# A 16-batch attention and expert block: batch loops written out, maxima two quads ahead, batch ends spread over the next batch

## The chip, the cores and the metric

The kernel runs on one core of one Trainium2 chip. The metric is the device time of one execution, in microseconds; of several runs the median counts. The core has five engines with queues of their own: PE (matrix products), DVE (reductions and elementwise work), ACT (activations), POOL (elementwise work, and DMAs whose addresses come from a table) and SP (issues the other DMAs). Each engine takes its instructions strictly in their written order and waits on semaphores.

## The reference, cut to what matters

```python
xn = layernorm(x)                              # x: 16 batches x 512 tokens x 128
qkv = (xn @ Wqkv.T + bqkv)                     # 16 heads of 8
attn = softmax(q k^T / sqrt(8))                # 16 x 16 heads x 512 x 512
a = (attn @ v) @ Wo.T + bo
gate = softmax(xn @ gate_w + gate_b)           # 8 experts, the 2 largest are kept
e = gelu(gelu(xn @ w1 + b1) @ w2 + b2) @ w3 + b3
out = x + a + sum over the 2 kept experts of gate * e
```

## The kernel before, in words

**Attention.** Each of the 16 batches (`b`) has 16 units (`UNITS`). A unit is one group of four heads (a quad) against one chunk of 128 keys. PE makes four score matmuls of 512 columns (L875) in two halves, ACT turns each half of 1024 columns into exps (L662), and one unit later PE multiplies them with v (`pv_unit`, L701; four matmuls that run side by side, recorded as eight). q and k are split into three bf16 parts by POOL (`split`, L447 to L454), written to DRAM as stacked rows by SP (`write_rows`, L311) and read back, a quad at a time, into `qstack` and `kstack` (`read_rows`, L323).

**Maxima.** The exps need the row maximum of the scores beforehand. So every batch computes its scores a second time the other way round: 64 matmuls (`max_tiles`, L689) and 64 DVE reductions (L939). In batch `b` these are the 64 tiles for batch `b + 1`, spread over 15 units, into three PSUM banks in turn. When all 64 are there, DVE splits them in three bf16 parts (`split_max`, L945 to L952), PE turns them (`max_turn`, L718), DVE copies them, and SP sends them through DRAM into `qstack`.

**Batch ends.** Between two batches stands a list of steps (`AUX`, in expert batches `AUX_MOE`): the turned maxima, the last `pv_unit`, q, k and v of a later batch (`xq_turn`, `q_proj`, `k_proj`, `v_proj`), the attention output (`out0` to `out3`, L742), `att_turn` and the output projection `wo` (L750).

**Experts.** All tokens are scattered to 72 slot tiles of 256 rows: POOL issues two indirect DMAs for each of 64 token tiles (`scatter`, L518), at units that `scatter_unit` gives: 3 to 62 of the whole program. Batches 4 to 9 (`MOE0` to `MOE1`) each have 12 slot tiles worked off after their units (`slot_turn`, `up`, `mid`, `down`). From batch 10 on POOL gathers the results (L528) and DVE adds them up (`combine`, L1081).

**Run-up.** Before the first exp stand the layer norm, q and k of batches 0 to 2, the gate, all 64 maxima of batch 0, the choice of experts (`route`) and their places (`place_experts` on DVE, L1040 to L1063). SP also clears `slot_rows` with 18 DMAs (L295) in pieces between the row writes and reads.

**Order and loops.** Two hardware loops, one over batches 0 to 3 and one over 4 to 9, hold two batches in each turn; batches 10 to 15 are written out. POOL alone has batches 0 to 3 written out too.

## Time and profile before

| | |
|---|---|
| three runs, us | 1304.06, 1311.71 (median), 1317.55 |
| profiled execution, us | 1310.96 |
| its span, first to last instruction, us | 1308.8 |
| mean granted TensorE clock | 0.944 of full |
| busy, us | PE 1197.6, DVE 868.3, ACT 725.9, POOL 424.3 |
| first exp starts at, us | 123.09 |
| first exp of batches 1, 4 and 10, us | 184.60, 351.56, 969.79 |
| first exp of batch 15 and end, us | 1262.25, 1308.80 |

Clock 1.00 in a window is TensorE's full rate of 2.4 GHz, 0.50 is 1.2 GHz. A busy figure is a sum over the program; what a change is worth in a stage is read from that stage's own windows and waits.

### The profile page before, as it was taken

What the parts mean: (1) busy time and instruction counts of PE and PEld (TensorE: products, weight loads), DVE (VectorE), ACT (ScalarE), POOL (GpSimd) and SP (SyncE); (2) the same over time, 40 slices, a digit from 0 to 9 for tenths busy, and PEclk for the clock granted to TensorE, in tenths of its full rate; (3) what the DMA queues carried; (4) which work ended last, traced back from release to release, by engine and by line L of the source; (5) the groups of instructions that cost most, each with busy time, mean ns of one, the idle gap of its engine ahead of it and who ended that gap; (6) DMA issues with size and microseconds to landing.
All of it is one profiled execution on the core that took longest, in us unless ns stands there. A gap on an engine that the chain in (4) does not pass through costs nothing.

```text
span 1308.8 us, 21323 instructions
## 1 busy us (share of the span) xinstructions
PE 1197.6 (92%) x6561; PEld 565.1 (43%) x6562; DVE 868.3 (66%) x1746; ACT 725.9 (55%) x971; POOL 424.3 (32%) x444
## 2 busy tenths in 40 slices
PE   3385999899999999999999999999999999989987
PEld 2121233333327737725935833862862332323232
DVE  5998879688793493275285248258259889868941
ACT  2111657567675575466476446457456656645666
POOL 5614777757502002002002000200225655633520
PEclk9665999999999999989999969999999999979999
DMA  6890236635374564553573661654654545253110
GB/s 245 263 303 28 71 91 197 182 91 183 91 213 150 168 178 141 167 172 88 182 226 80 190 207 40 189 178 129 182 181 106 176 109 180 83 174 89 50 44 9
DMA packets 137212, 190.59 MB, mean 146 GB/s; under 512 B 13536, under 2 KB 107488, under 8 KB 137056
## 3 DMA queue, kind: packets, MB, share of 16 engines
q1 hardware_dynamic: 128912, 172.46, 43.5%
q0 software_dynamic: 8192, 16.79, 4.3%
q8 instruction: 55, 0.90, 0.3%
q14 instruction: 53, 0.43, 0.1%
HBM read 111.87 MB, written 73.92 MB: 142 GB/s over the span
## 4 chain that ended last, share of the span: by engine, by line
PE 69%; DVE 18%; issue 4%; DMA 3%; POOL 3%; ACT 2%; SPq 1%; DVEq 0%; POOLq 0%; ACTq 0%
PE psV L701 15%; PE psS L875 13%; DVE mx L939 10%; PE psM L689 10%; PE psS L779 10%; PE psS L789 5%; PE psS L769 5%; PE psX L689 5%; DVE w_e L1081 2%; DVE xn L932 2%; PE psS L761 1%; DMA stack_rows<-parts 1%; ACT probs L662 1%; DMA out<-w_e 1%; PE psS L742 1%
## 5 line engine op out<-in xcount | busy, mean ns | idle before, releaser
L662 ACT ACTIVATE probs<-psS 128x1024 f32<-128x1024 f32 x512 | 496.6, 1022 | 251.5 <-PE psS L875 251.3
L939 DVE TENSOR_REDUCE mx<-psM 128x1 f32<-128x512 f32 x688 | 449.7, 683 | 63.0 <-PE psM L689 59.0
L875 PE MATMUL psS<-qstack,kstack 75*128 75x512 bf16 x1024 | 314.3, 393 | 12.4 <-issue 5.6
L701 PE MATMUL psV<-probs,v_s 128*32 128x512 f32 x2048 | 282.4, 624 | 0.6 <-ACT probs L662 0.6
L689 PE MATMUL psM<-kstack,qstack 72*128 72x512 bf16 x688 | 264.4, 406 | 18.6 <-DVE mx L939 17.7
L939 DVE TENSOR_REDUCE mx<-psX 128x1 f32<-128x512 f32 x336 | 229.4, 683 | 18.7 <-PE psX L689 17.2
L616 ACT ACTIVATE h<-psS,w_e 128x256 f32<-128x256 f32 x288 | 120.9, 471 | 152.5 <-PE psS L779 150.8
L528 POOL DMA_INDIRECT w_e<-slot_outs,slots x128 | 122.0, 953 | 157.7 <-ACT probs L662 79.0
L689 PEld LDWEIGHTS psM<-kstack,qstack 72*128 72x128 bf16 x688 | 62.2, 99 | 245.3 <-DVE mx L939 190.4
L875 PEld LDWEIGHTS psS<-qstack,kstack 75*128 75x128 bf16 x1024 | 99.4, 101 | 136.3 <-ACT probs L662 23.2
L689 PE MATMUL psX<-kstack,qstack 72*128 72x512 bf16 x336 | 135.7, 404 | 9.7 <-DVE mx L939 9.5
L985 DVE COPY xT<-psS 128x256 f32<-128x256 f32 x72 | 30.6, 425 | 164.8 <-PE psS L761 164.8
L518 POOL DMA_INDIRECT slot_rows<-xn,slots x128 | 123.4, 964 | 40.0 <-issue 33.4
L779 PE MATMUL psS<-h,w_e 128*128 128x256 f32 x576 | 136.2, 379 | 0.0
L535 POOL TENSOR_TENSOR xres<-xres,bo_s 128x512 f32<-128x512 f32 x16 | 20.5, 1281 | 288.1 <-DMA xres<-in_x 287.9
L447 POOL TENSOR_SCALAR parts<-qk_f 128x512 bf16<-128x512 f32 x28 | 17.4, 621 | 288.3 <-ACT qk_f L603 242.4
L779 PEld LDWEIGHTS psS<-h,w_e 128*128 128x128 f32 x576 | 104.2, 190 | 14.2 <-ACT h L616 3.0
L701 PEld LDWEIGHTS psV<-probs,v_s 128*32 128x32 f32 x2048 | 41.0, 109 | 99.1 <-issue 86.4
L789 PE MATMUL psS<-w_e,h 128*128 128x128 f32 x576 | 80.3, 282 | 0.2
L689 PEld LDWEIGHTS psX<-kstack,qstack 72*128 72x128 bf16 x336 | 33.3, 99 | 106.3 <-DVE mx L939 83.2
L769 PE MATMUL psS<-xT,w_e 128*128 128x256 f32 x288 | 74.3, 380 | 0.0
L789 PEld LDWEIGHTS psS<-w_e,h 128*128 128x128 f32 x576 | 69.8, 191 | 4.4 <-ACT h L616 1.4
(148 smaller groups left out, 834.4 us busy)
## 6 DMA issues: line engine op xcount, KB each, us to landing
w_e<-in_wall SPq DMA_DIRECT2D x72, 578.0 KB, 4.0
stack_rows<-parts SPq DMA_DIRECT2D x84, 384.0 KB
qstack<-stack_rows SPq DMA_DIRECT2D x64, 288.0 KB
kstack<-stack_rows SPq DMA_DIRECT2D x64, 288.0 KB
slot_rows<-h SPq DMA_DIRECT2D x18, 512.0 KB, 9.9
xs<-slot_rows SPq DMA_DIRECT2D x72, 128.0 KB, 3.7
slot_outs<-ys SPq DMA_DIRECT2D x72, 128.0 KB, 3.8
stack_rows<-probs SPq DMA_DIRECT2D x12, 384.0 KB
```

What stands on the lines that cost most here:

```text
L518: pool.indirect_dma_start(out=xs_d, out_offset=bass.IndirectOffsetOnAxis(ap=slots[:, k, t:t + 1], axis=0), in_=xn[:, t, :], in_offset=None ...
L528: pool.indirect_dma_start(out=gathered[g % 2][:, CH * k + c, :], out_offset=None, in_=ys_d, in_offset=bass.IndirectOffsetOnAxis(ap=slots[: ...
L616: act.activation(dst[:, c, :], psS[:, bank, c * SLOT:(c + 1) * SLOT], ACT.Gelu, bias=w_e[t % WBUFS][:, at + c:at + c + 1]).then_inc(done, 1)
L662: act.activation(probs[:, u % CH, 2 * half:2 * half + 2, :], psS[:, 2 * half:2 * half + 2, :], ACT.Exp, scale=SCALE).then_inc(s_exp, 1)
L689: pe.matmul(max_banks[i % 3], qstack[par][0:STACK, h, c * P:(c + 1) * P], kstack[par][0:STACK, h, :], start=True, stop=True).then_inc(s_mx ...
L701: mm = pe.matmul(psV[32 * j:32 * (j + 1), :], v_s[par][:, kc, 9 * h:9 * h + 32], probs[:, u % CH, j, :], start=(kc == 0), stop=(kc == CH - 1),
L769: mm = pe.matmul(psS[:, 0, c * SLOT:(c + 1) * SLOT], w[:, c * P:(c + 1) * P], xT[t % 2][:, :], start=True, stop=True)
L779: mm = pe.matmul(psS[:, 1, c * SLOT:(c + 1) * SLOT], w[:, at:at + P], h1[:, k, :], start=(k == 0), stop=(k == 1))
L789: mm = pe.matmul(psS[:, 3, c * P:(c + 1) * P], h2[:, k, c * P:(c + 1) * P], w[:, at:at + D], start=(k == 0), stop=(k == 1))
L875: mm = pe.matmul(psS[:, j, :], kstack[par][0:SROWS, h, kc * P:(kc + 1) * P], qstack[par][0:SROWS, h, :], start=True, stop=True)
L939: dve.reduce_max(mx[:, c, h:h + 1], max_banks[(CH * h + c) % 3], AX.X).then_inc(s_mx, 1)
L985: dve.tensor_copy(xT[t % 2][:, :], psS[:, 2, 0:SLOT]).then_inc(s_xT, 1)
```

## The change

1. Every engine's batches are written out; the two loops are gone.
2. A ring of three PSUM banks (two `psM`, one `psX`) holds maxima and all end-of-batch results. `RING` lists all uses in PE's order; a use waits until the use three places earlier has been emptied (`ring_free`).
3. Maxima run two quads ahead of the exps (`AHEAD_QUADS`) instead of a batch ahead: four tiles in every unit. They are split and turned for each quad (`mturn`, 64 times instead of 16), ACT copies them instead of DVE, and SP sends them straight to `qstack` with four small DMAs (`max_rows`), without DRAM.
4. The end-of-batch steps of batch `b - 1` and the projections of batch `b + 2` stand in units of batch `b` (`aux_of`). The expert stage holds expert steps alone.
5. The run-up has q, k, v of two batches and 32 maxima. Three quarters of the normalising goes to POOL; `route`, `place_experts` and the ranks go into batch 0, POOL's `place` behind its `split` of batch 0. All 18 clears stand behind the second row read.
6. The scatters start at unit 20 instead of 3 and end at unit 61; `split` stands at unit 12, `write_rows` at unit 14.

```diff
-        GATES_FIRST = 11
-        MAX_UNITS = 15
+        GATES_FIRST = 5
...
+        def max_quad(b, u):
+
+            quad = QUADS * b + u // CH + AHEAD_QUADS
+            return quad if quad < QUADS * NB else None
+
+        def wo_unit(b):
+            return 13 if b < MOE0 else 6
+
+        def aux_of(b, u):
+
+            steps = []
+            quad = QUADS * b + u // CH + 1
+            if u % CH == 0 and AHEAD_QUADS <= quad < QUADS * NB:
+                steps.append(("mturn", quad))
+            if u in (1, 2) and b:
+                steps += [("out", CH * (b - 1) + 2 * (u - 1) + c) for c in range(2)]
+            if u == 5 and b:
+                steps.append(("att", b - 1))
+            if b and u == wo_unit(b - 1):
+                steps.append(("wo", b - 1))
+            if has_proj(b) and u in (7, 9, 10, 11):
+                steps.append(({7: "xq", 9: "q", 10: "k", 11: "v"}[u], b + 2))
+            if b == 0 and u == 8:
+                steps += [("rank", 0), ("rank", 1)]
+            return steps
...
-        def scatter_unit(t):
-            return 3 + t * 12 // 16 if t < UNITS else UNITS - 1 + (t - UNITS) * 47 // 48
+        def scatter_unit(t):
+            return 20 + t * 42 // TILES
...
+            def max_rows(quad):
+
+                sp.wait_ge(s_mT, quad + 1)
+                for j in range(QUAD):
+                    sp.dma_start(qstack[quad // QUADS % 2][STACK:SROWS, QUAD * (quad % QUADS) + j, :],
+                                 mT[quad % 2][SPLITS * j:SPLITS * (j + 1), :]).then_inc(s_mrow[quad % 2], 16)
...
+            for g in range(2):
+                write_rows(g, first_parts[g])
+                sp.wait_ge(s_rows, ROWS * (g + 1))
+                sp.wait_ge(s_ones, 2 * (g + 1))
+                for q in range(QUADS):
+                    read_rows(g, q)
+            sp.wait_ge(s_zset, 1)
+            clear(0, 18)
+            for quad in range(AHEAD_QUADS):
+                max_rows(quad)
...
+            def body(b):
+                for u in range(UNITS):
+                    for kind, quad in aux_of(b, u):
+                        if kind == "mturn":
+                            max_rows(quad)
+                    if u == 1 and 1 <= b < NB - 1:
+                        sp.wait_ge(s_rows, ROWS * (b + 2))
...
+                    if u == 14 and has_proj(b):
+                        write_rows(b + 2)
...
+                    if u == 12 and has_proj(b):
+                        split(b + 2)
+                    if u == 15 and b == 0:
+                        place()
...
+                    if kc == 0:
+                        pe.wait_ge(s_mrow[quad % 2], MROW * (quad // 2 + 1))
```

POOL, from batch 1's `split` to batch 2's, before (L518 is a scatter DMA, two for each token tile; L535 the bias on `xres`; L447 to L454 the first half of a `split`):

```order
L518 DMA slot_rows<-xn,slots 18432x128 x18
L535 TENSOR_TENSOR xres<-xres,bo_s 128x512
L518 DMA slot_rows<-xn,slots 18432x128 x14
L447 TENSOR_SCALAR parts<-qk_f 128x512
L449 TENSOR_TENSOR qk_r<-qk_f,parts 128x512
L452 TENSOR_SCALAR parts<-qk_r 128x512
L454 TENSOR_TENSOR parts<-qk_r,parts 128x512
```

and the same place in the changed kernel (L497 the scatter DMA, L517 the bias, L413 to L420 the split):

```order
L497 DMA slot_rows<-xn,slots 18432x128 x10
L517 TENSOR_TENSOR xres<-xres,bo_s 128x512
L497 DMA slot_rows<-xn,slots 18432x128 x40
L413 TENSOR_SCALAR parts<-qk_f 128x512
L415 TENSOR_TENSOR qk_r<-qk_f,parts 128x512
L418 TENSOR_SCALAR parts<-qk_r 128x512
L420 TENSOR_TENSOR parts<-qk_r,parts 128x512
```

Between two splits stand 50 scatter DMAs instead of 32.

SP around the end of a batch, before (the maxima go out ahead of the last quad's rows; the row write of L311 comes last):

```order
L330 DMA max_rows<-mT 48x512
L335 DMA qstack<-max_rows 3x8192
L398 REGISTER_ALU
L323 DMA qstack<-stack_rows 72x4x512
L323 DMA kstack<-stack_rows 72x4x512
L317 REGISTER_ALU
L319 ISA
L319 DMA turned_rows<-xqT 128x512
L301 REGISTER_ALU
L306 ISA
L311 DMA stack_rows<-parts 128x3x512
L311 DMA stack_rows<-parts 384x1x512
```

and in the changed kernel, from batch 3 to batch 4 (L304 is the row write of `write_rows`, which waits for POOL's split; L318 the maxima of a quad; L310 the row reads):

```order
L304 DMA stack_rows<-parts 128x3x512
L304 DMA stack_rows<-parts 384x1x512
L318 DMA qstack1<-mT1 3x512 x4
L310 DMA qstack0<-stack_rows 72x4x512
L310 DMA kstack0<-stack_rows 72x4x512
```

The maxima of the second quad of the next batch now stand behind the row write in SP's queue.

PE at the end of a batch, before (the attention output, q and v of later batches, the turned attention, k, `wo`, and the loop's branch):

```order
L742 MATMUL psS<-ident_s,ot 128x128 x16
L721 REGISTER_ALU
L722 REGISTER_ALU
L723 MATMUL psM<-xqT,wq_s 128x512
L730 MATMUL psM<-wv_s,xvT 128x128 x4
L678 MATMUL psV<-ident_s,att 128x128 x4
L725 MATMUL psX<-xqT,wk_s 128x512
L750 MATMUL psV<-wo_s,attT 128x128 x4
L261 REGISTER_ALU
L261 COMPARE_AND_BRANCH
```

and two units of the changed kernel (L849 scores, L688 maxima, L700 `pv_unit`; between L700 and the next maxima stand the turned maxima L714 in the first unit and q's projection L721 in the second):

```order
L849 MATMUL psS<-qstack,kstack 128x512 x2
L688 MATMUL psM<-kstack,qstack 128x512
L700 MATMUL psV<-probs,v_s 32x512 x4
L714 MATMUL psM<-ident_b,mparts 12x128 x4
L688 MATMUL psX<-kstack,qstack 128x512
L688 MATMUL psM<-kstack,qstack 128x512
L849 MATMUL psS<-qstack,kstack 128x512 x2
L688 MATMUL psM<-kstack,qstack 128x512
L849 MATMUL psS<-qstack,kstack 128x512 x2
L688 MATMUL psX<-kstack,qstack 128x512
L700 MATMUL psV<-probs,v_s 32x512 x4
L721 MATMUL psM<-xqT,wq_s 128x512
```

The steps of the batch end stand one or two at a time inside units, between maxima that use the same banks.

## Rows read from the trace of the kernel before

**Rows 1.** The page's first part: busy time and share of the span.

```profile
PE 1197.6 (92%) x6561; PEld 565.1 (43%) x6562; DVE 868.3 (66%) x1746; ACT 725.9 (55%) x971; POOL 424.3 (32%) x444
```

**Rows 2.** Windows: stretch, its length, busy time (instructions) by engine, clock, DMA, GB/s.

```profile
297.34:351.56 54.22, 53.25 (x308) 19.26 (x307) 44.71 (x81) 37.11 (x41) 35.89 (x39) 1.00 0.46 142
351.56:450.73 99.17, 97.87 (x567) 59.08 (x564) 54.49 (x103) 58.17 (x91) 12.63 (x14) 1.00 0.53 162
123.09:184.60 61.51, 56.70 (x305) 19.71 (x304) 48.83 (x90) 36.10 (x40) 49.02 (x56) 0.90 0.28 81
184.60:362.36 177.76, 170.53 (x970) 60.51 (x969) 143.13 (x254) 116.53 (x130) 122.51 (x129) 0.99 0.47 144
362.36:969.79 607.43, 596.03 (x3352) 356.79 (x3350) 320.19 (x603) 342.59 (x532) 50.28 (x54) 0.97 0.53 158
969.79:1262.25 292.46, 274.00 (x1505) 93.76 (x1505) 248.35 (x507) 175.63 (x194) 149.92 (x157) 0.96 0.42 123
```

**Rows 3.** The chain in order of time, one unit of batch 0: start, length, what.

```profile
136.62 1.00 PE psV L701 x8
137.62 0.32 PE psM L689
...
138.16 0.43 PE psS L875 x2
```

**Rows 4.** Timeline of PE at the end of batch 3.

```profile
342.41 0.38 PE L718 MATMUL psX<-ident_b,mparts 128*48 128x128 bf16 x4 [0.84 <-DVE mparts L952]
...
344.51 1.97 PE L742 MATMUL psS<-ident_s,ot 128*128 128x128 f32 x16
...
350.35 0.60 PE L875 MATMUL psS<-qstack,kstack 75*128 75x512 bf16 x2
```

**Rows 5.** Chain and window at turns of the expert loop.

```profile
549.42 2.90 issue
...
760.10:784.00 23.90, 23.90 (x71) 5.84 (x69) 12.58 (x19) 10.24 (x10) 1.26 (x1) 0.50 0.81 251
```

**Rows 6.** Timeline of POOL in batch 3: two scatter DMAs, first and last piece of a split.

```profile
337.18 0.96 POOL L518 DMA_INDIRECT slot_rows<-xn,slots  x1 [0.30 <-issue]
338.44 0.96 POOL L518 DMA_INDIRECT slot_rows<-xn,slots  x1 [0.31 <-issue]
...
348.32 0.62 POOL L447 TENSOR_SCALAR parts<-qk_f 128x512 bf16<-128x512 f32 x1 [8.93 <-issue]
...
355.22 1.16 POOL L454 TENSOR_TENSOR parts<-qk_r,parts 128x512 bf16<-128x512 f32 x1
```

**Rows 7.** Chain, batch 11: last split piece, then the row write's landing, then `out`.

```profile
1029.15 1.16 POOL parts L454
...
1034.21 5.99 DMA stack_rows<-parts
...
1040.21 4.92 DMA out<-w_e
```

**Rows 8.** Run-up: the page's sixth part, SP's timeline, and two windows.

```profile
slot_rows<-h SPq DMA_DIRECT2D x18, 512.0 KB, 9.9
...
62.69 0.32 SPq L323 DMA_DIRECT2D qstack<-stack_rows  x1
...
60.00:70.00 10.00, 8.45 (x48) 3.82 (x47) 8.13 (x30) 3.73 (x7) 0.00 (x0) 0.81 0.68 169
80.00:90.00 10.00, 8.82 (x20) 2.40 (x19) 9.24 (x19) 2.51 (x3) 2.20 (x3) 0.50 1.05 382
```

**Rows 9.** DVE: chain with four maxima, timeline with a maxima split, chain of `place_experts`.

```profile
1012.50 2.40 DVE mx L939 x4
...
395.47 0.20 DVE L945 TENSOR_SCALAR mparts<-mx 128x64 bf16<-128x64 f32 x1
...
118.38 1.08 DVE xT L1040
...
127.80 0.06 DVE etile L1063
```

More of the change, by code:

```diff
@@ new lines, in build_block_kernel @@
+        LAST = [("out", CH * (NB - 1) + c) for c in range(CH)] + [("att", NB - 1), ("wo", NB - 1)]
+        FIRST = [("xq", 0), ("xq", 1)] + [(kind, g) for g in range(2) for kind in ("q", "k", "v")]
+        FIRST_MAX = [("max", n) for n in range(AHEAD_QUADS * UNITS)]
+        FIRST_TURN = [("mturn", quad) for quad in range(AHEAD_QUADS)]
+        RING = FIRST + FIRST_MAX + FIRST_TURN
+        for b in range(NB):
+            for u in range(UNITS):
+                RING += max_of(b, u)[0:2] + aux_of(b, u) + max_of(b, u)[2:4]
@@ L473, in route @@
             def route():
-                w, tmp = w_gate, wide[1]
+                w = w_gate
                 pool.wait_ge(s_gdve, 1)
@@ new lines, in take_quad, with expert @@
+            def take_quad(quad):
+                act.wait_ge(s_pvu, CH * (quad + 1))
+                if quad >= QUADS:
+                    act.wait_ge(s_outt, CH * (quad // QUADS))
+                act.activation(ot[:, quad % QUADS, :], psV[:, :], ACT.Copy).then_inc(s_ot, 1)
+            def expert(kind, t, b):
+                n = PER * (b - MOE0) + t
+                mm, done, bank, dst, at = (s_h1m, s_h1, 0, h1, BIAT) if kind == "up" else \
+                    (s_h2m, s_h2, 1, h2, BIAT + 2)
+                act.wait_ge(mm, n + 1)
+                for c in range(2):
+                    act.activation(dst[:, c, :], psS[:, bank, c * SLOT:(c + 1) * SLOT], ACT.Gelu,
+                                   bias=w_e[t % WBUFS][:, at + c:at + c + 1]).then_inc(done, 1)
@@ L671, in _ @@
-            batches(act, body)
+                    if u % CH == 0 and now and not (u == 0 and pv_in_tail(b - 1)):
+                        take_quad(now // CH - 1)
+                    for kind, n in aux_of(b, u):
+                        aux(kind, n)
+                    if b == 0 and u == 1:
+                        act.wait_ge(s_gshift, 1)
+                        act.activation(ex, shifted, ACT.Exp).then_inc(s_gexp, 1)
+                if pv_in_tail(b):
+                    take_quad(QUADS * (b + 1) - 1)
@@ L674, in _ @@
+                if is_moe(b):
+                    expert("up", 0, b)
+                    for t in range(PER):
+                        expert("mid", t, b)
+                        if t + 1 < PER:
+                            expert("up", t + 1, b)
+            for b in range(NB):
+                body(b)
+            for kind, n in LAST:
+                aux(kind, n)
         @block.tensor
@@ L846, in _ @@
+            for kind, n in FIRST_TURN:
+                aux(kind, n)
             pe.wait_ge(s_lread, NB // 4)
             pe.wait_ge(s_cst, 1)
[L848 to L856 removed]
@@ L873, in body @@
+                        if u == 0 and half == 1 and b and is_moe(b - 1):
+                            pe.wait_ge(s_y, AHEAD + PER * (b - MOE0))
                         for j in range(2 * half, 2 * half + 2):
@@ L1130, in _ @@
-            batches(dve, body)
-            combine(NB - 1)
+                statistics(i)
+            for i in range(1, LN_GROUPS):
+                invert(i, lambda ins: ins.then_inc(s_rstd, 1))
+            for h in range(AHEAD_QUADS * QUAD):
+                for c in range(CH):
+                    max_tile(CH * h + c)
+                if h % QUAD == QUAD - 1:
+                    split_max(h // QUAD)
+                for g in range(GATES_FIRST + 2 * h, GATES_FIRST + 2 * h + 2):
+                    if g % 4 == 1 and 4 < g <= NB + 1:
+                        read_logits(g // 4 - 1)
@@ new lines, in _, with body @@
+            dve.wait_ge(s_ones, 5)
+            def body(b):
+                for u in range(UNITS):
+                    tiles = [n for _, n in max_of(b, u)]
+                    for n in tiles[0:2]:
+                        max_tile(n)
+                    for kind, n in aux_of(b, u):
+                        aux(kind, n)
+                    for n in tiles[2:4]:
+                        max_tile(n)
+                    if tiles and u % CH == CH - 1:
+                        split_max(max_quad(b, u))
+                    for g, n in combine_steps(UNITS * b + u):
+                        combine(g, n, n + 2)
+                    if b == 0 and u < 6:
+                        route(u)
+                    if b == 0 and u == 9:
+                        place_experts()
+                if is_moe(b):
+                    expert("slot_turn", 0, b)
+                    expert("slot_turn", 1, b)
+                    for t in range(PER):
+                        if t + 2 < PER:
+                            expert("slot_turn", t + 2, b)
+                        expert("down", t, b)
@@ L1135 @@
+            for b in range(NB):
+                body(b)
+            for kind, n in LAST:
+                aux(kind, n)
+            for g in range(NB):
+                if g == NB - 1 or combine_unit(g) + CH > UNITS * NB:
+                    combine(g)
 def kernel(**inputs):
```

762 lines of the change are left out of this document (317 added, 445 removed).

## The prediction

> **What bounds the kernel now.** The page comes first: PE is busy 92% of the span, DVE 66% [rows 1]. The windows then show where the other 8% are. In a plain batch PE is busy 53.25 of 54.22 us and in an expert batch 97.87 of 99.17 [rows 2]: one idle microsecond per batch, the batch end included. The chain of one unit agrees: it stays on PE, 1.00 us for the product with v, 0.32 for the first maximum after it, 0.43 for two scores, so 0.22 for any other matmul [rows 3]. A unit with four maxima is 1.00 + 0.32 + 3 × 0.22 + 2 × 0.43 = 2.84 us of PE. So a step moved from the batch end into a unit still costs its PE time. What can be won lies elsewhere: in the run-up (first exp at 123.1 us), in the loop turns, and in the batches after 10, where PE is busy 274.0 of 292.5 us.
>
> The question I asked next: who else is near its limit in a stage? In batches 1 to 4 it is POOL. One scatter DMA takes 0.96 us and the next starts 1.26 us after it, so a token tile takes 2.53 us; a split takes from 348.32 to 356.38, 8.06 us [rows 6]. Before, a batch of 54 us has 16 tiles and a split, 48.5 us. That fits, barely.
>
> **Loops written out.** At a turn PE's queue issues nothing for 2.90 us, and after the turn at 757 us the clock is 0.50 (1.2 GHz instead of 2.4) for 23.9 us [rows 5]. Priced by the whole stage: the time from unit 4 of batch 4 to batch 10 is 607.43 us; six undisturbed expert batches less the 10.8 us already gone are 6 × 99.17 − 10.8 = 584.2. The turns cost **23.2 us** there, and all of it goes.
>
> **Run-up, −24 us.** The first exps need the maxima's rows in `qstack`, and SP sends them behind the second row read and all 18 clears. Before, that read is issued at 62.7 us; two clears and a transfer are no longer ahead of it, 3.7 us less, so 59. It moves 8 × 288 KB at the 169 GB/s of the window 60 to 70, 14 us: 73. The clears are 18 × 512 KB at 382 GB/s, 1.37 us each [rows 8]: 24.7 us, to 98; then the maxima: first exp at **99 us instead of 123**. Bounds: 82 if the small transfers needn't wait for the clears (an estimate of when 32 maxima are reduced, 0.60 us each [rows 9], with the third normalised group at about 62), 104 if the reads take longer.
>
> **Batch 0, +7.5 us.** It takes over the routing and `place_experts`, which holds DVE for 9.5 us [rows 9]. Sixteen units at 2.84 are 45.4; the first two at half clock after the idle run-up +5.7; DVE's routing some 4; `place_experts` 9; turned maxima, ranks and projections 5: 69 us against 61.5 [rows 2]. Bounds +2 and +14.
>
> **Batches 1 to 3, +34 us.** This is the step that decides. POOL works in order, and the split of batch `b + 2` at unit 12 stands behind all scatters due by then. Scatters now come at 64 tiles in 42 units, 1.52 × 2.53 = 3.85 us of POOL per unit, and a unit takes 2.84 plus its share of the batch end, some 3.4. POOL falls behind from unit 20 on. SP waits for the split at unit 14 in `write_rows`; behind that wait stand the maxima of the next batch's second quad, and PE waits for these at unit 4. Unit 20 begins 13.8 us into batch 1 (4 × 2.84, a turn 0.4, four outputs 1.8, 0.2). POOL then needs 63 tiles × 2.53 = 159.4, three splits × 8.3 with their gaps = 25, two biases 2.8: the split of batch 5 ends 187.2 us later. From a split's end (1030.31) to its rows' landing (1040.2) it is 9.9 us [rows 7], and the maxima land about 1 behind: 11. So unit 4 of batch 4 starts no sooner than 13.8 + 187.2 + 11 = 212 us after batch 1's first exp, against 177.8 now [rows 2]: **+34.2**. It shows as two waits. The one at unit 4 of batch 3: 39 tiles, two splits and a bias are 116.5 us, so at 13.8 + 116.5 + 11 = 141 us against 123 without it, 18 us; the rest at unit 4 of batch 4. At unit 4 of batch 2 it is just met. Idle PE starts again at half clock, as at the loop's turn; of 23.9 us at half rate up to 12 are lost, I take **+7** behind the last wait (0 to 12); behind the first one it is hidden in POOL's time.
>
> I take the maxima to land behind the rows: `out`, issued behind the rows in the trace, lands 4.92 us after them [rows 7]. The Trainium skill ("DMA: Bandwidth & Descriptors", section "Queues, rings and completion order") says that completion on one issuing engine's queue is not first in, first out: a small DMA on few engines may be complete while a wide one ahead of it isn't. By that rule the maxima could overtake the rows by up to those 6 us, and the time would be 1340 instead of 1346. That a small transfer overtakes a wide one no run here shows; `out` came behind, and I go by it.
>
> **Expert batches, +4 us each.** PE's work grows by three more turns, 3 × 0.38 = 1.1 [rows 4]. DVE's four split operations of about 0.2 us [rows 9] now stand in each quad between reductions; with three banks a maximum waits some 0.3 us, 4 × 0.3 + 0.4 for the outputs = 1.6. And at the stage's start the v, q and k steps filled PE while the first rows turned and the first gelu ran; without them some 1.3 us. Sum 4, bounds 1.1 (PE's work alone) and 6. Six batches: **+24**, which eats the 23.2 of the loop turns: +1.
>
> **Batches 10 to 14, −2.5 us.** A batch end in PE time: 350.35 − 342.41 = 7.9, less 1.0 for the last product with v and 0.3 idle, is 6.6 [rows 4]. So a batch is 45.4 + 6.6 + 1.1 + 1.6 = 54.7, and with the additions on DVE between outputs and splits some 58: 290 against 292.5 [rows 2], where batch 13's wait (some 13 us) goes and the rest comes back. Bounds −18 (54.7 and a bit each) and +5.
>
> **Batch 15, +12 us.** Its first eight units now hold the last 32 maxima, 32 × 0.22 = 7, three turns 1.1, and batch 14's outputs, turn and `wo`, about 4. Bounds 8 and 14. The end behind the last exp stays.
>
> **Sum.** −24 + 7.5 + 34.2 + 7 + 1 − 2.5 + 12 = +35.2. The profiled execution is 1310.96 us with a span of 1308.8, and stands 0.75 below the median, so the forecast is **1346 us**, slower by 2.7%.
>
> **Rivals.**
> *POOL's lag harms nobody* (rows come in time, or the change doesn't put SP's maxima behind the split after all). Then batches 1 to 3 take 3 × 54.7 + 13.8 = 177.9, as before, and the 7 us of half clock go: −24 + 7.5 + 0 + 1 − 2.5 + 12 = −6, **1306**. Against it: the orders of POOL and SP leave no other way, and 3.85 us per unit is above any unit's length in a plain batch.
> *Faster: the batch ends do hide in the units.* PE's busy time may contain waits that the trace can't show, and a turn or an output could then slip in free. It decides if a unit with a step stays near 2.84 us: 6.6 us for each of 11 batches from 4 on, less 1.1 for the turns, is −60, with the lag **1286**. For it: DVE is free for 0.44 us of each unit. Against it: scores 0.22 us apart leave nothing between them [rows 3]. The Trainium skill ("Perfetto Trace Analysis", section "Identifying the Most-Contended Engine") speaks for this rival: matmul busy time is said to be no measure of PE's headroom, and LDWEIGHTS busy time a better one, which is 19.26 of 54.22 here. By that rule PE would have room, and the time would be the rival's.
> *The lag is dodged and the first exp comes at 82 us*, with the expert batches at their lower bound: 1306 − 17 − 17 = **1272**.
>
> **How the numbers follow.** Forecast 0.62, with its own range 1318 to 1372 from the bounds above. No harm from the lag 0.18, batch ends hidden 0.12, the third 0.03, and 0.05 for something worse than 1372. A change within 1% is about what a measurement of this kernel can tell from none: 1298.6 to 1324.8. The first rival splits over faster and same, the forecast's low end reaches into same: faster 0.19, same 0.17, slower 0.64. The range that leaves out 2 in 10 is 1290 to 1374.
>
> **What would show it.** Right: POOL back to back from unit 20 on until batch 4; PE idle some 18 us in batch 3 and some 9 us in batch 4, at unit 4, waiting for `qstack<-mT`; first exp near 99 us right behind the last clear; no 2.9 us issue gaps; expert batches of 103 us; half clock behind the waits. Wrong: first exp before 90, no wait for `qstack<-mT` above 3 us, or expert batches under 100 us. The likeliest error is the size of the steps in units (0.3 us per split), which counts in every batch.

## The result, and the profile after

The changed kernel takes **1391.43 us** (median of 4 runs, 1385.37 to 1393.73); the kernel before, run beside it on the same chip, 1314.63 (4 runs). The ratio is 1.058, 95% interval 1.049 to 1.067. Forecast was 1346 us, range 1290 to 1374: the sign was right, the size not, and the time lies outside the range. The profiled execution of after took 1385.37 us, with a span of 1383.6.

First exp to first exp, in us, with the terms of the forecast:

| stretch | before | after | change | forecast |
|---|---|---|---|---|
| start to first exp | 123.09 | 108.31 | −14.8 | −24 |
| batch 0 | 61.51 | 76.54 | +15.0 | +7.5 |
| batch 1 to unit 4 of batch 4 | 177.76 | 211.04 | +33.3 | +34.2 |
| from there to batch 10 | 607.43 | 625.77 | +18.3 | +7 and +1 |
| batches 10 to 14 | 292.46 | 303.56 | +11.1 | −2.5 |
| batch 15 and end | 46.52 | 58.35 | +11.8 | +12 |
| span | 1308.77 | 1383.57 | +74.8 | +35.2 |

The largest term and the last were right. The other four are 9, 7.5, 10 and 14 us worse than forecast, all in one direction. The page of the changed kernel ("after" from here on) has, against [rows 1], a PE that is busy 23 us longer and whose share falls from 92 to 88%:

```profile
PE 1220.3 (88%) x6754; PEld 573.2 (41%) x6754; DVE 890.7 (64%) x1874; ACT 758.1 (55%) x1034; POOL 460.8 (33%) x493
```

The windows of after, for the stretches of the table and for one expert batch (columns as in [rows 2]):

```profile
108.31:184.85 76.54, 65.60 (x276) 18.65 (x275) 57.96 (x106) 38.78 (x45) 36.58 (x44) 0.76 0.10 33
184.85:395.89 211.04, 182.29 (x1033) 64.46 (x1032) 154.23 (x304) 122.16 (x142) 148.22 (x155) 0.94 0.38 114
395.89:1021.66 625.77, 601.27 (x3405) 353.77 (x3403) 323.04 (x656) 354.72 (x555) 50.19 (x54) 0.99 0.49 147
490.05:596.00 105.95, 101.80 (x581) 59.55 (x580) 55.94 (x114) 60.46 (x95) 8.36 (x9) 1.00 0.48 145
1021.66:1325.22 303.56, 277.75 (x1557) 96.00 (x1557) 267.61 (x557) 186.78 (x216) 156.63 (x165) 0.98 0.42 116
```

In an expert batch PE idles 4.15 us (105.95 less 101.80) where it idled 1.3 before [rows 2]. In the last batches it is DVE that is busy 88% of the time, and PE idles 26 us.

**The lag.** POOL in batch 3 of after (its timeline; scatters back to back, then first and last piece of the split):

```profile
305.37 0.96 POOL L497 DMA_INDIRECT slot_rows<-xn,slots  x1 [0.30 <-issue]
...
306.36 0.63 POOL L413 TENSOR_SCALAR parts<-qk_f 128x512 bf16<-128x512 f32 x1
...
313.25 1.18 POOL L420 TENSOR_TENSOR parts<-qk_r,parts 128x512 bf16<-128x512 f32 x1
```

SP's timeline shows the row write right behind it, and the maxima of the next quad behind that:

```profile
314.66 5.18 SPq L304 DMA_DIRECT2D stack_rows<-parts  x6
319.88 4.58 SPq L318 DMA_DIRECT2D qstack<-mT  x4
```

And PE at unit 4 of batch 3 and of batch 4 (its timeline; the bracket is the idle time ahead and what ended it):

```profile
326.02 1.03 PE L849 MATMUL psS<-qstack,kstack 75*128 75x512 bf16 x2 [14.25 <-DMA qstack<-mT]
...
394.82 1.03 PE L849 MATMUL psS<-qstack,kstack 75*128 75x512 bf16 x2 [10.05 <-DMA qstack<-mT]
```

The split ends at 314.43, PE goes on 11.6 us later: the chain of the forecast, step for step.

**The run-up.** The chain of waits of after names another last worker than the forecast did:

```profile
13.40 4.20 DVE xn L923 x16
...
48.59 0.80 POOL xn L486
49.39 36.45 POOL xn L486 x47
85.89 1.12 PE psS L678 x4
...
104.04 1.73 DMA qstack<-mT
```

POOL normalises 48 tiles in 37.2 us, 0.78 us each, where DVE takes 4.20 us for 16, 0.26 each; the gate's turns wait for POOL, and the last maxima stand behind them on PE.

### The profile page after: what moved, and what is told of

Same layout as the page of the kernel before. It is cut to its first block, busy times and chain, and to the rows that moved or that the text cites. A ratio compares the mean times of both kernels' runs of the same rounds, so it can differ in the third digit from the quotient of the medians.

```text
span 1383.6 us, 19549 instructions
## 1 busy us (share of the span) xinstructions
PE 1220.3 (88%) x6754; PEld 573.2 (41%) x6754; DVE 890.7 (64%) x1874; ACT 758.1 (55%) x1034; POOL 460.8 (33%) x493
## 4 chain that ended last, share of the span: by engine, by line
PE 64%; DVE 22%; POOL 5%; issue 3%; SPq 2%; ACT 2%; DMA 2%; DVEq 0%; POOLq 0%
DVE mx L930 12%; PE psV L700 12%; PE psS L849 11%; PE psS L775 9%; PE psM L688 8%; PE psS L785 5%; PE psX L688 4%; PE psS L765 4%; POOL xn L486 3%; PE psM L721 2%; DVE w_e L1061 2%; PE psS L757 1%; DMA qstack<-mT 1%; DVE mparts L940 1%; PE psX L734 1%
## 5 line engine op out<-in xcount | busy, mean ns | idle before, releaser
L930 DVE TENSOR_REDUCE mx<-psM 128x1 f32<-128x512 f32 x691 | 455.0, 682 | 106.1 <-PE psM L688 104.4
L849 PE MATMUL psS<-qstack,kstack 75*128 75x512 bf16 x1024 | 313.5, 388 | 29.8 <-DMA qstack<-mT 29.4
L688 PE MATMUL psM<-kstack,qstack 72*128 72x512 bf16 x691 | 263.6, 395 | 27.7 <-DVE mx L930 25.5
L700 PE MATMUL psV<-probs,v_s 128*32 128x512 f32 x2048 | 281.5, 622 | 0.6 <-ACT probs L650 0.6
L930 DVE TENSOR_REDUCE mx<-psX 128x1 f32<-128x512 f32 x333 | 227.0, 682 | 48.3 <-PE psX L688 47.6
L517 POOL TENSOR_TENSOR xres<-xres,bo_s 128x512 f32<-128x512 f32 x16 | 20.4, 1275 | 476.8 <-DMA xres<-in_x 476.6
L849 PEld LDWEIGHTS psS<-qstack,kstack 75*128 75x128 bf16 x1024 | 100.3, 100 | 136.4 <-DMA qstack<-mT 27.5
L688 PE MATMUL psX<-kstack,qstack 72*128 72x512 bf16 x333 | 132.0, 396 | 14.9 <-DVE mx L930 12.6
L497 POOL DMA_INDIRECT slot_rows<-xn,slots x128 | 123.0, 961 | 56.1 <-issue 34.5
L688 PEld LDWEIGHTS psM<-kstack,qstack 72*128 72x128 bf16 x691 | 66.9, 98 | 164.5 <-DVE mx L930 80.6
L785 PE MATMUL psS<-w_e,h 128*128 128x128 f32 x576 | 83.2, 287 | 6.0 <-ACT h L614 5.6
L700 PEld LDWEIGHTS psV<-probs,v_s 128*32 128x32 f32 x2048 | 40.8, 109 | 109.5 <-issue 97.5
L688 PEld LDWEIGHTS psX<-kstack,qstack 72*128 72x128 bf16 x333 | 32.9, 99 | 111.7 <-DVE mx L930 62.1
L983 DVE TENSOR_TENSOR ys<-psS,w_e 128x256 f32<-128x256 f32 x72 | 30.5, 424 | 75.4 <-PE psS L785 75.4
L785 PEld LDWEIGHTS psS<-w_e,h 128*128 128x128 f32 x576 | 69.7, 191 | 15.7 <-ACT h L614 10.8
L765 PE MATMUL psS<-xT,w_e 128*128 128x256 f32 x288 | 74.2, 380 | 0.0
```

The lines of the kernel that those rows point to most:

```text
L497: pool.indirect_dma_start(out=xs_d, out_offset=bass.IndirectOffsetOnAxis(ap=slots[:, k, t:t + 1], axis=0), in_=xn[:, t, :], in_offset=None ...
L688: pe.matmul(ring_bank("max", n), qstack[par][0:STACK, h, c * P:(c + 1) * P], kstack[par][0:STACK, h, :], start=True, stop=True).then_inc(s ...
L700: mm = pe.matmul(psV[32 * j:32 * (j + 1), :], v_s[b % VBUFS][:, kc, 9 * h:9 * h + 32], probs[:, u % CH, j, :], start=(kc == 0), stop=(kc = ...
L765: mm = pe.matmul(psS[:, 0, c * SLOT:(c + 1) * SLOT], w[:, c * P:(c + 1) * P], xT[t % 2][:, :], start=True, stop=True)
L785: mm = pe.matmul(psS[:, 3, c * P:(c + 1) * P], h2[:, k, c * P:(c + 1) * P], w[:, at:at + D], start=(k == 0), stop=(k == 1))
L849: mm = pe.matmul(psS[:, j, :], kstack[par][0:SROWS, h, kc * P:(kc + 1) * P], qstack[par][0:SROWS, h, :], start=True, stop=True)
```

## The experiments

Times are medians of 4 runs; the ratio is against the kernel before, run on the same chip in turn (its median was 1303 to 1305 us there, so times of these runs are not set against the 1391.43 above, ratios are). What single stretches do is read from the profiled execution of each. In whole time four of the runs on the changed kernel, those with normalising on DVE, the early memset, the late row write and the six additions left out, have ratios of 1.056 to 1.062 and can't be told from the changed kernel itself (1.058, interval 1.049 to 1.067): what is said of them rests on stretches alone. Such a stretch varies too: batches 10 to 13 took 245.6 us in the profiled execution of after, and 246.6 to 259.3 in six runs whose edits don't touch them. The edits are cut to their main lines; "..." marks a cut.

### Loops alone

```diff
-                with eng.Fori(0, MOE0 // 2) as i:
-                    for par in range(2):
-                        body(2 * i + par, i, par, False)
+                for b in range(MOE0):
+                    body(b, b // 2, b % 2, False)
```

(the same for batches 4 to 9, in the kernel before.)

> The kernel before with its two loops written out and nothing else changed: part 1 of the change alone. Theory (the loop turns cost 23.2 us from batch 4 to batch 10, and all of it goes): batches 5 to 9 take 99.2 us each instead of 99.2 to 110.1, no issue gap of 2.9 us is left, batch 2 falls from 57.8 to about 54.2, and the time falls by 23 to 27 us, to about 1287. Rival (long straight code costs PE's queue as much as a branch does, only elsewhere): gaps with nothing to wait for come back inside the batches and the time falls by less than 8 us.

Measured: 1286.79 us, ratio 0.988 (0.981 to 0.995); span 1284.2. A window over one expert batch:

```profile
444.46:543.55 99.09, 98.12 (x569) 59.26 (x568) 54.80 (x103) 58.26 (x90) 8.38 (x9) 1.00 0.54 164
```

All six expert batches take 99.1 to 99.2 us, and batch 4 to batch 10 594.67 instead of 618.23: −23.6, forecast −23.2. The rival falls: from batch 4 to batch 10 no idle stretch of PE is longer than 0.8 us. The whole time fell by 16.5 us against the median beside it (1303.32), less than the 23 to 27 expected; the interval of the ratio reaches from 7 to 25 us and can't decide this.

### The lag: POOL's rate and SP's order

First the scatters are spread (in the changed kernel); the loads of the first expert tiles, which wait for all of them, move from unit 9 to unit 15 of batch 4, behind both waits:

```diff
-            return 20 + t * 42 // TILES
+            return 18 + t * 56 // TILES
...
-                    if u == 9 and is_moe(b):
+                    if u == (15 if b == MOE0 else 9) and is_moe(b):
```

> The changed kernel with the scatters over units 18 to 73 instead of 20 to 61 (1.16 tiles a unit instead of 1.52, so 2.9 us of POOL a unit), and SP's loads for the first expert tiles of batch 4 at unit 15 instead of 9. Theory (POOL's lag is what PE waits for at unit 4 of batches 3 and 4): both waits go, 14.8 and 10.7 us of idle PE, with the half clock behind them 2 and 2 us: the four batches 1 to 4 take 56.5 us and the last 106 plus the first expert loads; the time falls by 28 to 33 us, to about 1361. If the loads come late for the first expert tile, some 5 us are given back at batch 4. Rival (the rows would be late anyway, since SP's row write lands late for a reason of its own): the waits at unit 4 stay above 8 us.

Measured: 1371.98 us, ratio 1.052 (1.045 to 1.058). Both waits are gone: the longest step from one unit to the next in batches 1 to 4 is 6.9 us instead of 17.7, and unit 4 takes 3.6. But the span is only 11.8 us shorter than that of after, where 28 to 33 were expected, since the later loads cost more than was allowed for: PE's timeline at the first expert tile of batch 4 waits twice for rows and goes on at half clock (its first product takes 1.91 instead of 1.03 us), so that the part from unit 15 on takes 62.57 us instead of 53.55. Batch 2, where PE idles for 1.8 us and then runs at half clock for 6.8, takes 63.4 instead of 56.5; why it idles there stays open.

```profile
419.88 0.69 PE L757 MATMUL psS<-ident_s,xs 128*128 128x128 f32 x2 [3.34 <-DMA xs<-slot_rows]
423.25 0.69 PE L757 MATMUL psS<-ident_s,xs 128*128 128x128 f32 x2 [2.69 <-DMA xs<-slot_rows]
423.74 1.91 PE L765 MATMUL psS<-xT,w_e 128*128 128x256 f32 x4
```

POOL's rate is the cause of the waits: with the scatters spread they are gone. Then SP's order alone:

```diff
                     if u == 1 and 1 <= b < NB - 1:
+                        write_rows(b + 1)
...
-                    if u == 14 and has_proj(b):
-                        write_rows(b + 2)
```

> The changed kernel with the row write of batch b at unit 1 of batch b - 1 instead of unit 14 of batch b - 2 in SP's queue, directly ahead of the row reads that need it; POOL's order stays. So the maxima for unit 4 no longer stand behind POOL's split. Theory (POOL's rate is the cause, SP's queue only says at which unit PE waits): the waits move from unit 4 to unit 8 of batches 3 and 4, where the rows are needed, and shrink by the four units that PE is further, less the row read: unit 8 of batch 4 starts some 10 us earlier than the 410.6 us of the changed kernel, and the time falls by 8 to 13 us. Rival (SP's order is the whole cause): the waits go and it falls by 25 us or more.

Measured: 1433.32 us, ratio 1.100 (1.091 to 1.109): a miss in size and sign. The wait moved to unit 8, as expected, though in batch 3 the step to that unit takes only 4.5 us; in batch 4 PE's timeline has

```profile
404.83 1.03 PE L848 MATMUL psS<-qstack,kstack 75*128 75x512 bf16 x2 [13.00 <-DMA qstack<-mT]
```

but nothing is won there: counted from batch 1's first exp, unit 8 of batch 4 starts after 225.5 us, and after 225.8 in the changed kernel. The maxima for unit 8 now stand behind a row write, the wait for its landing and eight row reads, in every batch, and the step from unit 7 to unit 8 takes 4 to 10 us in batches 5 to 14 instead of 3.4 to 5.1. Whatever waits ahead of a quad's maxima in SP's queue is paid by PE at that quad's first unit; POOL's rate says how much in batches 3 and 4.

### The run-up

```diff
-                invert(i, lambda ins: ins.then_inc(s_rstd, 1))
+                normalise(i)
...
-            for i in range(1, LN_GROUPS):
-                normalise(i)                      # POOL
```

> The changed kernel with the normalising of groups 1 to 3 back on DVE (0.26 us a tile in the trace) instead of POOL (0.78 us a tile). Theory (the run-up now ends with POOL's 48 tiles, 37 us, and not with the clears): the gate's turns no longer wait, the last of the 32 maxima is reduced before 90, and the first exp comes at 94 to 96 us, held by the clears that are out by about 92, as the prediction had it (99); the time falls by 12 to 14 us. Rival (the 18 clears or DVE's own work end as late): first exp at 104 or later. A second question is batch 0: if its first units stay at half clock, it keeps 76 us.

Measured: 1382.41 us, ratio 1.058 (1.051 to 1.064); first exp at **99.29 us**, the 99 of the prediction. The end of the run-up is now its chain: the clears (SP's timeline), then the maxima's transfer, with ACT's copy of the turned maxima ahead of it (chain of waits):

```profile
63.54 24.75 SPq L287 DMA_DIRECT2D slot_rows<-h  x18
```

```profile
87.76 0.60 ACT mT L576
...
91.46 5.28 DMA qstack<-mT
```

Two things end together here: the last clear is sent at 88.29, and ACT's copy ends at 88.35. So this run alone doesn't say that the clears hold the first exp; in the next one they do. The 9 us don't show in the whole time, which was to fall by 12 to 14: in this profiled execution batches 10 to 13 take 259.3 us instead of 245.6, at a mean clock of 0.92 instead of 0.98. Why they do is open.

Then, on top of it, the memset of ones moved out of the run-up's middle:

```diff
-            split(0, first_f[0], first_parts[0], True)
+            pool.wait_ge(s_xn, 1)
             pool.memset(kstack[1][64:96, :, :], 1.0).then_inc(s_ones, 1)
             pool.wait_ge(s_ones, 4)
+            split(0, first_f[0], first_parts[0], True)
```

> The kernel of the run with the normalising on DVE, and in addition POOL's memset of the ones in the second kstack ahead of its first split, as soon as the first normalised group is there. Theory (while POOL works, DVE's operations from SBUF to SBUF stand still: in the run-up of the changed kernel a small one, 0.18 us elsewhere, takes 6.74 us beside this memset of 6.92): the second row write and read come 5 to 7 us earlier, DVE's statistics no longer stand still there, and the first exp comes at 92 to 95 us instead of 99.3. Rival (the clears, which stand behind, hold it): it stays at 98 or more. In the whole time 5 us are about what can be told from none; it is read from the first exp.

Measured: 1381.50 us, ratio 1.062 (1.055 to 1.069); first exp at 100.73. DVE came free as expected: the small operation that took 6.74 us takes 0.16 to 1.14, and DVE's last normalising ends at 56.0 instead of 60.4. But the second read came later, issued at 60.99 and not at 58.22, and the chain of waits now runs over the clears behind it to the first exp (SP's timeline):

```profile
66.92 23.08 SPq L287 DMA_DIRECT2D slot_rows<-h  x18
```

The rival holds.

### The projections and the expert stage

PE of the changed kernel at the start and at the end of the expert stage of batch 5 (timelines; L757 turns an expert tile, L765 to L785 are its products):

```profile
545.74 0.44 PE L757 MATMUL psS<-ident_s,xs 128*128 128x128 f32 x2
547.26 0.41 PE L757 MATMUL psS<-ident_s,xs 128*128 128x128 f32 x2 [1.08 <-DVE xT L977]
...
549.46 1.99 PE L775 MATMUL psS<-h,w_e 128*128 128x256 f32 x8 [0.93 <-ACT h L614]
...
594.37 1.16 PE L785 MATMUL psS<-w_e,h 128*128 128x128 f32 x8 [0.93 <-ACT h L614]
```

Three waits, 2.9 us, which the kernel before filled with projections and `wo`. So the turn of x, q, k and v of batches 6 to 11 go back to the stage's start:

```diff
                     expert("slot_turn", 0, b)
+                    aux("xq", b + 2)
                     expert("slot_turn", 1, b)
                     expert("up", 0, b)
+                    for kind in ("q", "v", "k"):
+                        aux(kind, b + 2)
...
+                    if t == 3:                    # SP, among the expert tiles
+                        write_rows(b + 2)
```

> The changed kernel with the turn of x and the q, k and v projections of batches 6 to 11 back at the start of the expert stage of batches 4 to 9, where the kernel before has them; the splits and row writes behind them. Theory (the expert stage has 2 us of idle PE at its start and 0.9 at its end that these steps used to fill; in the units the same steps cost 3.6 us a batch): units 7, 9, 10 and 11 fall from 3.4 to 3.9 us to about 2.84, 3.6 us a batch, the part from unit 15 to the next batch grows by about 1.2 from 53.55; net -2.4 a batch, 14 us in six batches. Rival (the steps cost their PE time wherever they stand): the stage grows by 3 us and the batches stay within 1 us of 105.95.

Measured: 1420.26 us, ratio 1.089 (1.083 to 1.095), a miss. The units fell as expected, by 3.9 us a batch, and the stage's start grew by 1.4. But the row write stood ahead of an expert load in the queue; PE's timeline:

```profile
579.83 0.69 PE L766 MATMUL psS<-ident_s,xs 128*128 128x128 f32 x2 [5.55 <-DMA xs<-slot_rows]
```

With the row write behind the last expert load (`t == PER - XBUFS`):

> The kernel of the run with the projections in the expert stage, with the row write behind the last expert loads of the batch (after the tenth tile) instead of after the fourth. Theory (there the stage was held for 8 us by an expert load behind the 2.4 MB row write; its start alone took 1.4 us more for 3 us of projections): the wait for the expert rows goes, the stage from unit 15 takes about 55 us and batches 5 to 9 about 103.4 instead of 105.95, the time falls by some 14 us below the changed kernel. Rival (the write collides with other loads wherever it stands): the batches take 106 or more.

Measured: 1375.94 us, ratio 1.056 (1.050 to 1.061). One expert batch (window), against 105.95 and PE's 101.80 above:

```profile
592.81:696.32 103.51, 100.65 (x581) 59.88 (x580) 56.13 (x114) 60.37 (x95) 8.35 (x9) 1.00 0.48 146
```

2.4 us a batch, as expected; batches 4 to 9 take 635.2 us instead of 650.8. Batches 10 to 13, which the edit doesn't touch, took 252.4 instead of 245.6 in this execution.

### DVE between the maxima

DVE of the changed kernel around the turn of unit 4 in batch 5 (timeline; L930 are maxima, the four in between are the split):

```profile
504.13 0.18 DVE L940 TENSOR_SCALAR mparts<-mx 128x16 bf16<-128x16 f32 x1
504.35 0.17 DVE L942 SCALAR_TENSOR_TENSOR mr<-mx,mparts 128x16 f32<-128x16 f32 x1
504.55 0.18 DVE L945 CAST mparts<-mr 128x16 bf16<-128x16 f32 x1
504.77 0.19 DVE L947 TENSOR_TENSOR mparts<-mr,mparts 128x16 bf16<-128x16 f32 x1
504.86 0.68 DVE L930 TENSOR_REDUCE mx<-psM 128x1 f32<-128x512 f32 x1
```

0.73 us from the first to the next maximum. One operation instead of four, with the row maxima rounded to bf16 and the two lower parts left at zero:

```diff
-                dve.tensor_scalar(part[0], found, -1.0, None, ALU.mult).then_inc(s_mp, 1)
-                ...
+                dve.tensor_scalar(part[0], found, -1.0, None, ALU.mult).then_inc(s_mp, 4)
```

> The changed kernel with one DVE operation instead of four in the split of the maxima (the exps subtract the row maximum rounded to bf16; the two lower parts are zero). Theory (the turn units cost 0.77 us more than 2.84 where PE's turn is 0.38, because DVE spends 0.83 us on the four operations and has 0.44 free): units 0, 4, 8 and 12 of plain batches fall from 3.6 to 4.0 us to about 3.25, 1.5 to 2 us a batch, 22 to 30 us in all. Rival (ACT's copy, which stands behind the exps, holds the bank): they stay at 3.6 and the time within 6 us.

Measured: 1358.93 us, ratio 1.040 (1.032 to 1.047). Units 4 and 8 take 3.04 to 3.11 us instead of 3.61, with 0.2 handed on to the next unit; a plain batch 54.58 instead of 56.33, an expert batch 104.2 instead of 105.95: 1.75 us a batch. Two waits grow, though: unit 4 of batches 3 and 4 comes 20.3 and 15.4 us behind unit 3, instead of 17.7 and 13.5. Batch 1 to unit 4 of batch 4 takes 210.68 us, to 0.4 what it took; a faster PE only waits longer for POOL.

Then the additions of expert results:

```diff
+                    if c < CH - 1:
+                        continue
                     before = xn[:, t, :] if k == 0 else outbuf[g % 2][:, c, :]
```

> The changed kernel with six of the eight additions per batch left out of combine (only the last token chunk of each half is added, so most expert results are missing in the output); gathers, waits and stores stay. Theory (batches 10 to 13 of the changed kernel take 61.4, 61.4, 63.9 and 58.8 us, 5 more than batches 1 and 2, because DVE has 2.4 us more per batch to do between the maxima and some of it stands still beside POOL's split): they fall to 57 to 58 each, and the time by 13 to 18 us. Rival (the gathers, the row reads or half clock make the difference): they stay above 60.

Measured, with most expert results missing in the output: 1374.62 us, ratio 1.057 (1.050 to 1.063). Batches 10 to 13 take 58.4, 57.8, 59.6 and 56.6 us. Windows over these four, of the changed kernel first:

```profile
1021.66:1267.23 245.57, 225.95 (x1257) 78.49 (x1257) 214.99 (x445) 150.92 (x175) 124.55 (x132) 0.98 0.41 112
```

```profile
1023.08:1255.49 232.41, 222.30 (x1257) 78.21 (x1257) 191.08 (x378) 150.77 (x175) 123.99 (x132) 0.99 0.42 118
```

13.2 us less, at the lower end of what was expected. POOL's work and the transfers stayed, so it is DVE. "Six of the eight" are those of one group of 512 tokens; a batch of this stretch does the additions of nearly three such groups, 22 or 23 of them. DVE's additions in the two windows, of the changed kernel first (windows of their line):

```profile
1021.66:1267.23 245.57, 35.16 (x90) 0.98 0.41 112
```

```profile
1023.08:1255.49 232.41, 8.11 (x22) 0.99 0.42 118
```

So DVE had 8.8 us of additions a batch, where the expectation has 2.4. 17 of them a batch are left out, which took DVE 6.8 us, and the batch gets 3.3 us shorter.

### All causes at once

```diff
+            clear(0, 6)                           # SP, ahead of the first row write
...
-            return 20 + t * 42 // TILES
+            return 18 + t * 52 // TILES
...
-                    if u == 9 and is_moe(b):
+                    if u == (13 if b == MOE0 else 9) and is_moe(b):
```

with the normalising, the memset and the projections of the runs above.

> The changed kernel with the found causes undone together: normalising on DVE, the early memset, 6 of the 18 clears ahead of the first row write, scatters over units 18 to 69 with the first expert loads at unit 13 of batch 4, projections of batches 6 to 11 in the expert stage with the late row write. Theory (the causes add up): first exp at 91 to 95 us instead of 108.3 (the clears end 8 us earlier), no wait above 3 us at unit 4, batch 4 at about 105 and batches 5 to 9 at 103.5; span 1383.6 - 15 - 28 - 15 = about 1325. Rival (what one gives back the next wait takes): 1345 or more.

Measured: 1329.89 us, ratio 1.020 (1.011 to 1.028); span 1328.4, expected 1325. First exp at 94.10, batch 4 105.03, batches 5 to 9 103.5 to 103.8 us. The causes add up to within 3 us, and the rival (1345 or more) falls. Against the kernel with its loops written out (span 1284.2) the run-up is 28 us shorter, and given back are 16 in batch 0, 10 in batches 1 to 3 (56.4 to 58.7 us against 53.6 to 54.8 each), 28 in batches 4 to 9 (103.5 against 99.1), 7 in batches 10 to 14 and 12 in batch 15, so that it is 44 us longer in all.

### A version that beats both

The kernel with its loops written out still has two batches of 65 and 66 us, where DVE's additions wait for a store behind a row write. Two more output buffers:

```diff
-        outbuf = [w_e[2][:, i * CH * D:(i + 1) * CH * D].rearrange("p (c d) -> p c d", d=D) for i in range(2)]
+        outbuf = [w_e[2 + i // 2][:, i % 2 * CH * D:(i % 2 + 1) * CH * D].rearrange("p (c d) -> p c d", d=D)
+                  for i in range(4)]
```

> The kernel before with its loops written out (the earlier run) and four output buffers instead of two. Theory (in its batches 12 and 13, 65.25 and 66.32 us long, DVE's additions wait 2.4 and 3.9 us for a store that stands behind a row write in SP's queue; PE idles 2 to 3.4 us and then runs 17 us at half clock, twice): with two stores more in flight DVE never waits for one, both batches take 56 to 58 us, and the time falls by 15 to 18 us, to about 1270. Rival (the gathers come late themselves): they stay above 62.

Measured: 1269.95 us, ratio 0.974 (0.967 to 0.981). Batches 12 and 13 (windows), without half clock:

```profile
1051.85:1107.71 55.86, 53.64 (x305) 18.65 (x304) 50.31 (x106) 35.79 (x40) 33.29 (x35) 1.00 0.53 150
1107.71:1164.80 57.09, 52.09 (x297) 17.68 (x296) 52.16 (x106) 33.97 (x37) 30.87 (x32) 1.00 0.49 139
```

With the early memset and the one-operation split (maxima rounded to bf16) as well:

> The kernel before with loops written out, four output buffers, the memset of the second kstack's ones ahead of POOL's first split, and one DVE operation instead of four in the split of the maxima (row maximum rounded to bf16). Theory: beyond the run with four output buffers alone the run-up, which DVE bounds, gets 4 us shorter (a statistics operation of DVE stands still 4.4 us beside this memset), and each batch end 0.6 us, since PE's turn of the maxima waits 0.76 to 0.84 us for DVE's split: 13 us more, about 1257. Rival (PE fills that wait otherwise, and the clears hold the run-up): within 4 us of the other.

Measured: **1257.51 us, ratio 0.963** (0.957 to 0.970), 12.4 us below the run with the buffers alone; 13 were expected. First exp at 117.65 instead of 121.76; expert batches 98.4 instead of 99.1; the turn of the maxima (PE's timeline) follows the product with v without a wait, where [rows 4] has 0.84:

```profile
485.70 0.38 PE L718 MATMUL psX<-ident_b,mparts 128*48 128x128 bf16 x4
```

## Why the prediction was right in sign and wrong in size

The change moves several steps; the forecast gave each a term, and they are taken in turn.

**Loops, −23.2: right.** The run with that part alone gave −23.6 in the same stretch.

**Batches 1 to 3, +34.2: right, by its own chain.** Forecast from unit 20 to the end of the split of batch 5: 187.2 us; the trace has 199.20 to 384.45, 185.3. From the split to the maxima 11, measured 11.5 and 10.3. The two waits were put at 18 and 9 us and are 14.3 and 10.1 of idle PE. Spreading the scatters takes them away, and a faster PE leaves the end of the stretch where it was. The forecast's sentence on overtaking had no test: SP takes 9.8 us to issue the ten transfers, so the last of the maxima is sent at 323.8, when the rows are nearly all there (the row reads, which wait for them, are issued from 324.56, and the maxima land at 325.97).

**Half clock behind the last wait, +7: mis-sized.** Unit 4 of batch 4 took 5.23 us instead of 3.6, a loss of 1.6. Of the 13.7 us at 0.50 from 386.7 on, PE was idle for 8 (windows):

```profile
386.70:400.40 13.70, 5.58 (x20) 1.70 (x21) 3.09 (x4) 2.95 (x4) 1.44 (x2) 0.50 0.80 229
```

**Run-up, −24: the step that failed is "SP sends them behind the second row read and all 18 clears"** as the last of the chain. It counted the 32 reductions and the transfers, not what the gate's turns ahead of the last maxima wait for: 48 tiles on POOL, 37.2 us. The diff says that POOL takes this work over, and no row of the prediction prices it; DVE's 0.26 us a tile became 0.78. With it on DVE the first exp came at 99.29. That meets the 99 partly by luck: the chain over DVE's reductions ended within 0.1 us of the clears, where the forecast had it far earlier (first exp at 82 but for the clears). With six clears moved ahead as well, the first exp still came at 94.10.

**Batch 0, +7.5: mis-sized.** `place_experts` costs about what was said: its unit takes 12.9 us, 10.1 more than plain. Left out was the half clock behind that wait, the forecast's own mechanism at another place:

```profile
158.00:168.20 10.20, 6.69 (x21) 2.33 (x22) 6.58 (x11) 2.05 (x2) 9.17 (x13) 0.50 0.00 0
```

The next two units take 6.1 and 5.1 us, 5.5 more than 2.84 each. At the start PE is busy and at half clock for 22.4 us:

```profile
108.31:130.70 22.39, 22.39 (x70) 5.37 (x69) 15.11 (x27) 11.09 (x12) 6.55 (x8) 0.50 0.00 1
```

Units 1 to 3 take 5.39 us each there, 7.7 more than three at 2.84, where 5.7 was put for this. No run isolated these two; they are read from the trace alone.

**Expert batches, +4 each: mis-sized, 6.8.** "Some 1.3 us" for the steps that filled the stage's start was too little: with the projections back there a batch is 2.4 us shorter. "A maximum waits some 0.3 us" for the split was too little as well: 0.44 a quad by the run with one operation. PE's own three more turns, 1.1 us, stay. These make 5.3 of the 6.8; the other 1.5 us no run isolates. `wo` and the outputs, which had stood in the stage too, were in the units in every run of the changed kernel.

**Batches 10 to 14, −2.5: the step that failed is "some 58"** a batch. It is 54.7 and 3.3 for additions that mostly fit in, and both parts were too small. A batch without additions takes 56.3 to 56.5 us (batches 1 and 2), 1.7 more than 54.7, which is what the run with one operation in the split takes away again (1.75). The four batches with additions take 61.4 on average, 5 more than that; without 17 of their 22 or 23 additions they take 58.1. The additions stand between maxima, and each of the three banks waits for DVE. Part of it is the standstill described below; how much, no run says.

**Batch 15, +12: right** (11.8).

**The rivals.** "POOL's lag harms nobody" falls with the two waits, and the third, which needs a lag that is dodged and a first exp at 82 us, falls with it. "The batch ends do hide in the units" falls in every batch: unit 1 takes 3.95 us with two outputs, 1.11 more than 2.84, and two outputs are 0.98 of PE by [rows 4]. So the rule of the Trainium skill ("Perfetto Trace Analysis", section "Identifying the Most-Contended Engine") that the forecast set beside it, weight loads rather than matmuls as the measure of PE's room, did not hold here: PEld was busy 41% of the span, and two outputs put into a unit still cost more than their PE time.

**The range** missed because four terms came out beyond their upper bounds: the first exp (108.3 us, bound 104), batch 0 (+15.0, bound +14), the expert batches (+6.8 each, bound 6) and batches 10 to 14 (+11.1, bound +5). In most of this the cost of a step was taken on PE, and the engine on the other side of the bank, DVE, or of the row, POOL, was taken as free; in batch 0 it was the clock, and in the expert batches also the holes that the moved steps had filled.

## What to carry to other kernels

A step moved from one engine to another is priced by a row of the engine that takes it, and what waits for it is looked up, even where its duration seems small beside the rest. A step moved out of a stage with waits costs twice: in the units where it goes and in the holes that it filled. Where one engine's queue holds transfers for others behind a wait, as SP's does here, a faster consumer only waits longer; the slowest in-order queue in the stage is paced first.

## What the runs showed of the hardware

**DVE can stand still beside POOL, but not in its maxima.** DVE in the run-up of the changed kernel, and in batch 12 (timelines):

```profile
30.88 6.74 DVE L908 TENSOR_SCALAR small<-small 128x16 f32<-128x16 f32 x1
...
1191.46 1.02 DVE L945 CAST mparts<-mr 128x16 bf16<-128x16 f32 x1
...
1195.76 0.67 DVE L930 TENSOR_REDUCE mx<-psX 128x1 f32<-128x512 f32 x1
```

Elsewhere the first two operations take as little as 0.17 and 0.18 us, and the third, a maximum, takes 0.68 on average. POOL at these times (timelines):

```profile
30.67 6.92 POOL L529 MEMSET kstack<- 32x8192 bf16 x1
...
1191.26 1.19 POOL L415 TENSOR_TENSOR qk_r<-qk_f,parts 128x512 f32<-128x512 f32 x1
...
1195.41 1.15 POOL L415 TENSOR_TENSOR qk_r<-qk_f,parts 128x512 f32<-128x512 f32 x1
```

The first two end when POOL's operation does, while the maximum, read from PSUM, takes its usual time beside the same POOL work. The Trainium skill ("SBUF — State Buffer", section "Who interferes with whom") states it: DVE and POOL have one pair of SBUF ports in common, and an operation that needs it blocks the other engine's for its whole length; a reduction never does. The traces agree, 6.74 us beside 6.92 and a maximum of 0.67 beside 1.15; the prediction had no term for it.

**A short wait can be followed by a long stretch at half clock.** In the kernel with its loops written out PE idles less than 2 us in the 10.1 us before the granted clock falls to 0.50 (1.2 GHz) for 17.1 us, in batch 12 (windows):

```profile
1062.50:1072.60 10.10, 8.27 (x48) 2.32 (x46) 7.64 (x16) 6.37 (x7) 6.25 (x7) 1.00 0.96 295
1072.60:1089.70 17.10, 16.95 (x51) 3.99 (x51) 10.82 (x21) 6.75 (x7) 6.24 (x7) 0.50 0.31 80
```

Without that wait, with four output buffers, the batch took 55.86 us instead of 65.25. PE was busy for 17 us of the slow stretch, so a stage's busy time doesn't show such a loss; the clock in its window does.
